# Attention with relative positions: score versions divided at strips of 32 keys, and a narrow seventeenth piece

## What was changed

- Each of the four strips of 32 keys of a tile gets its own column at which version 1 ends and version 0 begins. What is left for the mask `m_ahead` is 33 columns for each strip, at most.
- The seventeenth piece needs only the 32x32 blocks on the diagonal: sixteen products of 32 columns and one mask `m_behind` of 128 columns for each strip, where there were sixteen products of 128 columns. Its exponential has 128 columns, goes to a buffer `ex` of its own, and GpSimd multiplies it with a table `own` of zeros and ones to the 512 columns that the values' product reads. This takes the place of the select.
- The ring of exponentials grows from 10 to 12, LAG from 6 to 7; the copy of the value bank comes one exponential earlier in relation to LAG, and the places of some steps between the pieces move by one.

```diff
--- before.py
+++ after.py
@@ -37,8 +37,8 @@
 TILES = QB // 128
 STACKS = 4
 PIECES = T + 1
-ETS = 10
-LAG = 6
+ETS = 12
+LAG = 7
 SLOTS = 2
 STRIP_DIAGONAL = T * 128 // 2 - 128
 GROUP = 4
@@ -68,15 +68,17 @@
     c, p = np.meshgrid(np.arange(128), np.arange(128), indexing="ij")
 
     low = p % 32
-    first = np.where((p < 32) & (((p == 0) & (c == 0)) | ((c >= 1) & (c <= p))), NEG, 0)
-    masks = np.stack([np.eye(128), np.where((c <= low + 1) & (c < 32), NEG, 0), np.where(p < 32, first, np.where(c < p, NEG, 0))],
-                     1).astype(bf)
+    extra = np.where((c <= low + 1) & (c < 32), NEG, 0)
+    ahead = np.where(((c == 0) & (low == 0)) | ((c >= 1) & (c <= low) & (c <= 32)), NEG, 0)
+    behind = np.where((c >= low - 1) & (c < 32), NEG, 0)
+    masks = np.stack([np.eye(128), extra, ahead, behind], 1).astype(bf)
+    own = np.where(c // 32 == p // 32, 1, 0).T.astype(np.float32)
 
     at, row = np.meshgrid(np.arange(129), np.arange(128))
     diagonal = np.where(((at > row) & (at < 32 * (row // 32) + 32)) | (at == row + 1), NEG, 0).astype(np.float32)
     no_next = np.zeros((128, T), np.float32)
     no_next[127, T - 1] = NEG
-    return {"turn": turn, "key_stack": key_stack, "masks": masks, "diagonal": diagonal, "no_next": no_next,
+    return {"turn": turn, "key_stack": key_stack, "masks": masks, "diagonal": diagonal, "no_next": no_next, "own": own,
             "eye": np.eye(128, dtype=np.float32)}
 
 
@@ -131,7 +133,7 @@
 
         banks = ctx.enter_context(nc.psum_tensor("banks", [128, 8, 512], F32))
 
-        masks = sb("masks_sb", [128, 3, 128], BF16)
+        masks = sb("masks_sb", [128, 4, 128], BF16)
         eye32 = sb("eye32", [128, 128], F32)
         natv = sb("natv", [128, T, 2, C], F32)
         mx = sb("mx", [128, H, T, 4], F32)
@@ -343,7 +345,7 @@
 
 def attention(nc, ctx, a, out, banks, masks, eye32, natv, natq, early, mx, nshift, xb, part_k, part_q, xb_in,
               borow, wguT, wdT, qst, kst, stack_in, urow, strip, no_next, in_rest, fixed_in):
-    eye, m_extra, m_ahead = masks[:, 0, :], masks[:, 1, :], masks[:, 2, :]
+    eye, m_extra, m_ahead, m_behind = (masks[:, k, :] for k in range(4))
 
     def sb(name, shape, dt, scope=ctx):
         return scope.enter_context(nc.sbuf_tensor(name, shape, dt))
@@ -373,6 +375,7 @@
     masked = sem("masked")
     pv_done = sem("pv_done")
     pv_free = sem("pv_free")
+    own_in = sem("own_in")
     nat_q = sem("nat_q")
     nat_z = sem("nat_z")
     z_sum = sem("z_sum")
@@ -455,11 +458,11 @@
 
 
 
-    PLACES = {("values", 0): -88, ("values", 1): -52, ("values", 2): -16, ("shifts", 0): 0, ("ez", 0): 1,
-              ("next", 0): 2, ("next", 2): 3, ("values", 3): 21, ("den", 0): 22, ("rden", 0): 24, ("mean", 0): 25,
-              ("mean", 2): 26, ("mean_T", 0): 30, ("wo", 0): 32, ("sum1", 0): 33, ("sum1", 2): 34,
-              ("stats1", 0): 37, ("stats1", 1): 38, ("stats1", 2): 39, ("stats1", 3): 40, ("rstd1", 0): 41,
-              ("norm1", 0): 42, ("norm1", 2): 43, ("x_parts", 0): 47, ("x_scale", 0): 49}
+    PLACES = {("values", 0): -87, ("values", 1): -51, ("values", 2): -15, ("shifts", 0): 0, ("ez", 0): 1,
+              ("next", 0): 2, ("next", 2): 3, ("values", 3): 22, ("den", 0): 23, ("rden", 0): 25, ("mean", 0): 26,
+              ("mean", 2): 27, ("mean_T", 0): 31, ("wo", 0): 33, ("sum1", 0): 34, ("sum1", 2): 35,
+              ("stats1", 0): 38, ("stats1", 1): 39, ("stats1", 2): 40, ("stats1", 3): 41, ("rstd1", 0): 42,
+              ("norm1", 0): 43, ("norm1", 2): 44, ("x_parts", 0): 48, ("x_scale", 0): 49}
     PLACES.update({("xq", y, k): 50 + 2 * k for y in (0,) for k in range(5)})
     PLACES.update({("xq", 2, k): 60 + 2 * k for k in range(5)})
     PLACES[("xq_T", 0)] = 73
@@ -522,6 +525,8 @@
         zprod = et[:, 0:4, :].rearrange("p k (t c) -> p (k t) c", c=C)
         masked_scores = sb("masked_scores", [128, 2, 1024], BF16, att)
         extra = sb("extra", [128, 2, 128], F32, att)
+        ex = sb("ex", [128, 2, 128], F32, att)
+        own = sb("own_sb", [128, 128], F32, att)
         neg = sb("neg", [128, UNITS, TILES], F32, att)
         nhl = sb("nhl", [128, UNITS, 2, TILES], BF16, att)
         shT = sb("shT", [2 * TILES, 2, 128], BF16, att)
@@ -761,34 +766,36 @@
                         pe.wait_ge(piece_taken, m - 2)
                     o = piece(m)
                     if p < T:
-                        cut = min(max(128 * p - i0, 0), QB)
-                        for v, cols in ((1, slice(0, cut)), (0, slice(cut, QB))):
-                            if cols.start < cols.stop:
-                                for g in range(4):
+
+                        cut = [min(max(128 * p + 32 * g - i0, 0), QB) for g in range(4)]
+                        for v in (1, 0):
+                            for g in range(4):
+                                c = slice(0, cut[g]) if v else slice(cut[g], QB)
+                                if c.start < c.stop:
                                     j = slice(128 * p + 32 * g, 128 * p + 32 * g + 32)
-                                    ins = pe.matmul(o[32 * g:32 * g + 32, cols], kst[0:STACK_ROWS, r, v, j],
-                                                    qst[0:STACK_ROWS, r, v, cols], start=(cols.start == 0),
-                                                    stop=(cols.stop == QB), skip_group_check=True)
-
-                        if i0 < 128 * p + 128 <= i0 + QB:
-                            lead = 1 if cut > 0 else 0
-                            for g in range(4):
+                                    ins = pe.matmul(o[32 * g:32 * g + 32, c], kst[0:STACK_ROWS, r, v, j],
+                                                    qst[0:STACK_ROWS, r, v, c], start=(c.start == 0),
+                                                    stop=(c.stop == QB), skip_group_check=True)
+
+                        for g in range(4):
+                            at = 128 * p + 32 * g - i0
+                            if 0 <= at <= QB:
                                 rows = slice(32 * g, 32 * g + 32)
-                                k0, k1 = (1 - lead, 32) if g == 0 else (0, 32 * g + 32)
-                                at = cut - 1 if g == 0 else cut
-                                ins = pe.matmul(o[rows, at + k0:at + k1], m_ahead[:, rows], eye[:, k0:k1],
+                                k0, k1 = int(at == 0), 33 if at < QB else 1
+                                ins = pe.matmul(o[rows, at - 1 + k0:at - 1 + k1], m_ahead[:, rows], eye[:, k0:k1],
                                                 start=False, stop=True, skip_group_check=True)
-                        elif 128 * p == i0 + QB:
-                            ins = pe.matmul(o[0:32, QB - 1:QB], m_ahead[:, 0:32], eye[:, 0:1],
-                                            start=False, stop=True, skip_group_check=True)
                     else:
                         for y in range(TILES):
-                            q = slice(128 * y, 128 * y + 128)
                             for g in range(4):
-                                j = i0 + 128 * y + 32 * g
-                                ins = pe.matmul(o[32 * g:32 * g + 32, q], kst[0:STACK_ROWS, r, 1, j:j + 32],
-                                                qst[0:STACK_ROWS, r, 1, q], start=(y == 0), stop=(y == TILES - 1),
-                                                skip_group_check=True)
+                                at = 128 * y + 32 * g
+                                j = i0 + at
+                                pe.matmul(o[32 * g:32 * g + 32, 32 * y:32 * y + 32], kst[0:STACK_ROWS, r, 1, j:j + 32],
+                                          qst[0:STACK_ROWS, r, 1, at:at + 32], start=(y == 0), stop=False,
+                                          skip_group_check=True)
+                        for g in range(4):
+                            rows = slice(32 * g, 32 * g + 32)
+                            ins = pe.matmul(o[rows, 0:128].rearrange("p (n c) -> p n c", n=TILES), m_behind[:, rows],
+                                            four_eyes, start=False, stop=True, skip_group_check=True)
                     ins.then_inc(piece_ready, 1)
 
                 def values(n):
@@ -943,6 +950,12 @@
                 def exps(n):
                     m = ring["score", n]
                     act.wait_ge(piece_ready, m + 1)
+                    if n % PIECES == T:
+                        if n // PIECES >= 2:
+                            act.wait_ge(masked, n // PIECES - 1)
+                        act.activation(ex[:, n // PIECES % 2, :], piece(m)[:, 0:128], ACT.Exp, scale=SCALE) \
+                            .then_inc(piece_taken, 1)
+                        return
                     if n >= ETS:
                         act.wait_ge(pv_done, n - ETS + 1)
                     act.activation(et[:, n % ETS, :], piece(m), ACT.Exp, scale=SCALE).then_inc(piece_taken, 1)
@@ -1013,6 +1026,7 @@
```

(14 more changed lines are left out.)

## The program it belongs to

```python
def _rel_shift(x):
    B, H, S, L = x.shape
    x = jnp.pad(x, ((0, 0), (0, 0), (0, 0), (1, 0)))
    x = x.reshape(B, H, L + 1, S)
    return x[:, :, 1:S + 1, :]
...
term1 = jnp.einsum('bhqd,bhkd->bhqk', Q, K)
term2 = jnp.einsum('bhqd,kd->bhqk', Q, r)
term3 = jnp.einsum('hd,bhkd->bhk', u, K)[:, :, None, :]
term4 = jnp.einsum('hd,kd->hk', v, r)[None, :, None, :]
scores = (term1 + term3 + _rel_shift(term2 + term4)) / jnp.sqrt(jnp.asarray(dk, dtype=x.dtype))
attn = jax.nn.softmax(scores, axis=-1)
out = jnp.einsum('bhqk,bhkd->bqhd', attn, V).reshape(B, S, H * dv)
return out @ Wo + bo
```

## The kernel as it stood

| what | before |
|---|---|
| time, median of 3 runs | 946.73 us (945.13 to 948.12) |
| profiled execution, its own time | 945.91 us |
| its span | 944.2 us |
| TensorE busy, products | 858.5 us (91%), 22497 instructions |
| VectorE busy | 738.0 us (78%) |
| ScalarE busy | 742.5 us (79%) |
| GpSimd busy | 416.1 us (44%) |
| granted TensorE clock, mean | 0.959 |
| exponential of a piece (L948, ScalarE), mean of 1088 | 601 ns |
| product of a piece (L769, TensorE), mean of 4864 | 348 ns |
| mask by a product (L779, TensorE), mean of 1024 | 201 ns |
| product of the seventeenth piece (L789, TensorE), mean of 1024 | 218 ns |
| select of the seventeenth piece (L1341, GpSimd), mean of 64 | 638 ns |

### Profiler output for the unedited kernel

The page is one execution under the profiler, slowest core; times in us unless marked ns, Lnnn a source line. Parts: engine busy times, 40 slices in busy tenths (PEclk is TensorE's granted clock), DMA queues, the critical chain, the costliest instruction groups (busy, mean ns, idle before and its releaser), DMA issues. The chain is left out here.

```text
span 944.2 us, 51097 instructions
## 1 busy us (share of the span) xinstructions
PE 858.5 (91%) x22497; PEld 684.9 (73%) x22497; DVE 738.0 (78%) x1128; ACT 742.5 (79%) x1446; POOL 416.1 (44%) x692
## 2 busy tenths in 40 slices
PE   5668999999999999999999999999999999999833
PEld 2425989798988786688987775788977776788623
DVE  3449988798988886888988877888988877888177
ACT  3625989898988888888988888888988878888621
POOL 3371862111113645993323536893123636972111
PEclk9767999999999999999999999999999999999965
DMA  8831212111221221121121111111122111110000
GB/s 242 241 98 35 57 53 58 47 56 53 58 51 53 54 55 32 50 54 48 56 63 52 44 49 50 37 50 55 54 65 55 52 43 41 51 49 13 14 0 11
DMA packets 38989, 54.34 MB, mean 58 GB/s; under 512 B 8936, under 2 KB 30376, under 8 KB 38568
## 3 DMA queue, kind: packets, MB, share of 16 engines
q1 hardware_dynamic: 35856, 48.86, 18.5%
q10 hardware_dynamic: 2912, 2.22, 0.9%
HBM read 45.02 MB, written 5.77 MB: 54 GB/s over the span
## 5 line engine op out<-in xcount | busy, mean ns | idle before, releaser
L948 ACT ACTIVATE et<-banks 128x512 f32<-128x512 f32 x1088 | 635.8, 601 | 64.8 <-PE banks L769 7.3
L769 PE MATMUL banks<-qst,kst 98*32 98x384 bf16 (+3 forms) x4864 | 454.9, 348 | 3.0 <-ACT et L948 2.9
L1095 DVE CUSTOM_DVE_ANT_0 masked_scores<-banks,strip 128x1024 bf16<-128x1024 f32 x272 | 332.2, 1222 | 83.7 <-PE banks L720 70.5
L808 PE MATMUL banks<-et,vst 128*32 128x128 f32 x8704 | 371.5, 272 | 11.3 <-ACT o_raw L967 11.0
L1100 DVE TENSOR_REDUCE mx<-banks 128x1 f32<-128x1024 f32 x240 | 293.6, 1223 | 58.6 <-PE banks L714 32.9
L808 PEld LDWEIGHTS banks<-et,vst 128*32 128x32 f32 x8704 | 284.2, 109 | 49.4 <-ACT et L948 16.4
L769 PEld LDWEIGHTS banks<-qst,kst 98*32 98x32 bf16 x4864 | 190.3, 96 | 47.3 <-ACT et L948 17.4
L714 PE MATMUL banks<-kst,qst 96*32 96x512 bf16 (+12 forms) x2560 | 205.8, 340 | 15.0 <-DVE mx L1095 7.5
L720 PE MATMUL banks<-kst,qst 96*32 96x512 bf16 (+10 forms) x2496 | 205.9, 348 | 3.2 <-DVE mx L1100 2.9
L1341 POOL TENSOR_SCALAR_AFFINE_SELECT et<-et 128x512 f32<-128x512 f32 x64 | 40.8, 638 | 284.1 <-ACT et L948 283.3
L714 PEld LDWEIGHTS banks<-kst,qst 96*32 96x32 bf16 x2560 | 92.5, 97 | 39.2 <-DVE mx L1095 15.4
(11 more groups left out here) (175 smaller groups left out, 828.7 us busy)
## 6 DMA issues: line engine op xcount, KB each, us to landing
kst<-parts_k SPq DMA_DIRECT2D x128, 96.0 KB
kst<-parts_k SPq DMA_DIRECT2D x128, 64.0 KB
qst<-parts_q SPq DMA_DIRECT2D x128, 48.0 KB
kst<-parts_k SPq DMA_DIRECT2D x128, 32.0 KB
qst<-parts_q SPq DMA_DIRECT2D x128, 32.0 KB
parts_q<-prt SPq DMA_DIRECT2D x21, 128.0 KB, 4.5
turn_sb<-turn SPq DMA_DIRECT2D x8, 256.0 KB, 8.7
qst<-parts_q SPq DMA_DIRECT2D x128, 16.0 KB
```

Of the source, the lines that this page charges most:

```text
L769: ins = pe.matmul(o[32 * g:32 * g + 32, cols], kst[0:STACK_ROWS, r, v, j], qst[0:STACK_ROWS, r, v, cols], start=(cols.start == 0), stop=(c ...
L808: ins = pe.matmul(pv_bank[32 * x:32 * x + 32, out_cols], vst[:, u % 3, jb, :], et[:, g, 128 * x:128 * x + 128], start=(p == 0), stop=(p == T),
L948: act.activation(et[:, n % ETS, :], piece(m), ACT.Exp, scale=SCALE).then_inc(piece_taken, 1)
L1095: dve.tensor_tensor_reduce(out=masked_scores[:, e % SLOTS, :], in0=slot(e), in1=strip[:, at:at + 1024], scale=1.0, scalar=-3.0e38, op0=ALU ...
```

## On the chip

Change in run time: -2.2%.

| | before | after |
|---|---|---|
| time, median of 4 runs each | 946.84 us | 925.41 us |
| ratio after to before | | 0.9776 (0.9762 to 0.979) |
| span of the profiled execution | 944.2 us | 923.4 us |
| TensorE products, busy | 858.5 us | 848.0 us |
| VectorE busy | 738.0 us | 739.3 us |

The account below looks back on a forecast made before the run. TensorE was taken to bound the kernel; 0.12 us a unit of score work, 7.7 us in all, plus 1 us of shorter waits, taken off 946.84 us, led to 938.0 us, range 931.0 to 945.0.

Parts of the forecast that it names:

- TensorE, busy 98.74 of 100 us from 200 to 300 us, bounds the kernel: Stretch where the change acts: TensorE is the limit, so shortening its queue of work shortens the kernel, 64 times.
- The score terms: TensorE's score work per unit: 0.06 us seventeenth piece, 0.08 us masks, less 0.02 us; 0.12 us, 7.7 us in all.
- the narrow piece: Seventeenth piece on TensorE, sixteen products of 32 columns: 0.16 us instead of 0.22 us, 0.06 us off each unit.
- the strips and their narrow masks: TensorE's masks of 33 columns: 0.02 us off each of four, about 0.02 us back for three more products.
- 1 us from ScalarE's shorter exponential: Seventeenth exponential, 0.60 to about 0.3 us, frees its bank earlier and removes some TensorE waits for L948: 1 us.
- GpSimd off the path: GpSimd's select of 0.64 us becomes a product near 1.4 us, harmless as GpSimd idles and values follow seven pieces behind.
- The rival that it would deliver the masked piece late: GpSimd, queued behind quantizing steps, stalls TensorE 0.2 us a unit: about 951 us; chance of slower 0.07.

## Review

### Why the prediction was wrong

The forecast was 938.0 us, range 931.0 to 945.0, from 7.7 us of work taken off TensorE. The direction held; the time, 925.4 us, lies under the range.

**The main cause, which the sum left out.** Of 21.4 us, about 15 come from the staging of the value bank: the kernel before with the staging alone, all its score products unchanged, took 931.2 us against 946.4 us. Each group of four units accumulates its values in one PSUM bank, and TensorE can't begin the next group until ScalarE has copied that bank out. Before, this copy stood one piece ahead of the values that need the bank, and TensorE waited at 15 places, 11.0 us in all. In the page before it was the last number of the row of the values' product:

```profile
L808 PE MATMUL banks<-et,vst 128*32 128x128 f32 x8704 | 371.5, 272 | 11.3 <-ACT o_raw L967 11.0
```

and among the waits of the trace (us in total, times, longest us) it reads

```profile
PE banks L808 <- ACT o_raw L967: 11.0, 15, 1.1
```

A stop also costs the overlap that products in a stream have. At the 15 places together, the new group's values began 17.6 us after the start of the score piece ahead of them in the kernel before, and 3.9 us after it with the staging changed: 13.8 us of the 15.2 us that the staging gave. Another wait went with it, that of score products for an exponential to free one of the three banks that the scores pass through: 2.9 us before, at ten places, and 0.7 us with the staging. The two together are 16.0 us, a little more than the time that went.

The step that failed is that the prediction gave the staging no term. It names LAG 7 once, as a reason why GpSimd is off the path ("values follow seven pieces behind"), and adds up nothing for it, although this row names the copy and the values that the staging lines move apart.

**TensorE, busy 98.74 of 100 us from 200 to 300 us, bounds the kernel, so what shortens its queue of work shortens the kernel.** The bound was right, and less work did shorten the kernel; but the sum took this work, and 1 us of waits for the exponential, for the only gain. The missing 1.26 us in that stretch were two stops of 0.66 and 0.60 us for this copy, which cost about 0.90 us each from start to start. The first is the one at 227.17 us; at the second, the values could have begun at 273.05, 0.22 us behind the score products, and began at 273.96:

```profile
272.83 0.53 PE L769 MATMUL banks<-qst,kst 98*32 98x512 bf16 x4
273.10 0.17 PE L782 MATMUL banks<-masks_sb 128*32 128x1 bf16 x1
273.96 0.43 PE L808 MATMUL banks<-et,vst 128*32 128x128 f32 x8 [0.60 <-ACT o_raw L967]
```

On an engine with overlapping products, a busy share understates what stops cost. The Trainium skill, "Perfetto Trace Analysis", section "Optimization Strategy", says to look for gaps on the engine that should be saturated and for the semaphore behind them; the one repeated gap here led straight to the term that was missing. The same page, section "Identifying the Most-Contended Engine", warns that busy time of matmuls is no good measure of how near TensorE is to its limit; the trace agrees, with 98.74 us busy and yet some 1.8 us to be had from two stops.

**The score terms, 0.12 us a unit, 7.7 us in 64 units (one head, 512 queries each).** Right in kind and somewhat large. In the trace the seventeenth piece went from 0.22 to 0.16 us, as forecast. Four masks went from 0.05 to 0.03 us at the place that the prediction read; at others they took 0.03 to 0.04 us before, so 0.02 us off for each was too much. A unit without other steps went from 11.32 to between 11.18 and 11.25 us. On the clock the score change took 931.2 us to 925.4 us, 5.8 us: with the seventeenth piece wide again the kernel took 927.8 us, so some 2.4 us are the narrow piece (forecast: 3.8), and some 3 us the strips and their narrow masks (forecast: 3.8). The split is rough, as the intervals of the runs behind it overlap slightly.

**1 us from ScalarE's shorter exponential, by shorter waits of TensorE for a free bank.** The waits shortened, but not by this. For the score products they were, in the kernel before and with the staging alone changed (us in total, times, longest):

```profile
PE banks L769 <- ACT et L948: 2.9, 10, 0.5
PE banks L769 <- ACT et L948: 0.7, 3, 0.3
```

In the changed kernel they are 0.7 us too, so the narrow exponential took nothing more off. Waits of the weight loads for the exponential were 17.4 us before and 16.5 us after. ScalarE's busy time fell by 24 us, from 742.5 to 718.4 us, without a gain to match: giving it back the wide exponential cost 2.4 us together with TensorE's wide piece, and that piece alone, at 0.06 us a unit, would account for 3.8 us.

**GpSimd off the path.** Right. The product that takes the place of the select there took 1.28 us instead of the select's 0.64 us (1.4 us was the estimate), GpSimd was busy 42 us longer, and TensorE waited for it 0.5 us in the whole kernel. The rival that it would deliver the masked piece late did not come about.

**Which part of the staging did it.** What counts is how many pieces the copy stands ahead of the values that need the bank. In the diff it seems to move up by one, but that is relative to LAG: it stays behind the eighth exponential of the new group, and LAG 7 has the first values follow eleven pieces of scores instead of nine. So the distance grew from one piece to three. Undoing the copy's one exponential in the changed kernel, distance two, cost 6.4 us (931.9 us), with ten waits of 4.0 us in all. In the kernel before, the copy moved up by one exponential alone, distance two, brought 8.1 us (938.3 us), by two, distance three, 11.5 us (935.1 us against 946.6 us), but then ScalarE stood 4.4 us for the old group's last values. LAG 7 makes the window between the last values of one group and the first of the next four pieces long instead of two. With the copy one piece behind the start of the window, TensorE does not wait for it, and ScalarE waits at one place only, as in the kernel before: 930.2 us with the ring left at 10 and 931.2 us with 12, so the deeper ring gave nothing with the scores as before. In the middle of the window, two pieces ahead of the values, the copy is still too late; that is the 931.9 us above. LAG 7 was run only together with the moved places of the other steps, since those must follow the copy; how much of the last 7 us is the places' own was not separated. The waits that went with them are 6.3 us of values that began late (10.2 us over the 15 places with the copy moved up alone, 3.9 us with the staging) and 2.2 us of score products waiting for an exponential, together somewhat more than the 7 us.

### What to carry to other kernels

Read the idle column of the bounding engine, however small beside its busy time, and look in the diff for whatever moves the releaser that it names: a one-line change of place can be worth more than the products that are taken away. Price a stop from start to start (when the next product would have begun in the stream, against when it did), not by the gap alone. Where one engine empties a buffer between its last and its next use, count in program order how many steps lie between the two, and put the copy where neither engine waits: here three pieces ahead of the next use and at least one behind the last. Moving the copy brings it nearer to one end as it leaves the other; widening the window does not.

### What the runs showed of the hardware

A stop of TensorE cost about 0.24 us more than its idle time shows, at granted clock 1.00: 0.90 us for 0.66 us idle before, and 0.41 us for 0.16 us with the copy moved up by one (a unit of 12.60 us against 12.19 us without the stop). Over all 15 stops of the kernel before the mean was less, 0.19 us: 13.8 us for 11.0 us idle.

In the kernel after, sixteen products of 32 columns, in four column groups and each with its own weight load, took 0.10 us (380.63 to 380.73), 6 to 7 ns each, so about 25 ns for each within its group. Four masks of 33 columns, one in each group, took 0.03 us (385.29 to 385.32), and four of 128 columns 0.05 us (383.95 to 384.00). The Trainium skill, "TensorEngine Tiling (Array Packing)", section "Instruction Overhead", says that a product of one column has the same latency as one of 60. The trace bears this out only in part: within a column group a mask of 33 columns is not four times cheaper than one of 128, and the durations, whose ends are modelled, are 168 ns for a mask of one column, 182 ns for 33 and 221 ns for 128. Whether the product or its weight load sets the 25 ns is not shown.
